# Convolution in quarters instead of halves, and a later place for projections and sums in a linear attention, in a twelve-layer kernel

## What was changed

In the linear attention the next row's `wq` projection moves from step 1 to step 2 and its `wv` projection from step 2 to step 3; on VectorE the residual addition moves from before the masks of step 2 to behind the masks and the reciprocal of step 2, and the sums of the taps move from step 3 of one row to step 1 of the next (the skip term likewise, from step 3 of the row with number 5 to step 1 of row 6).

In the convolution each 128 outputs are made in four quarters of 32 instead of two halves of 64, so each matmul takes 32 columns of the band instead of 64, and there are 1024 of them instead of 512. Two quarters read the flipped tokens as they lie (`tiles`), the other two read a copy that is moved by half a tile (`moved`). The tokens are flipped twice, once as a whole and once in halves of 64, so there are 16 flip matmuls instead of 8; a bank is used for two of the four blocks. Each sequence is copied out of PSUM in three copies instead of five.

```diff
--- before.py
+++ after.py
@@ -2008,36 +2008,26 @@
 
 
 
+
     nc = c.nc
     L, W = TAPS, D // TAP_GROUPS
     PER_BANK = BLK // NT
+    tiles = c.xT[:].rearrange("p k n -> p (k n)").rearrange("p (t d) -> p t d", d=D)
     with ExitStack() as stack:
         sb = c.tiles(stack, "L2a")
         band = [sb(f"band{g}", [P, W, L]) for g in range(TAP_GROUPS)]
-        window = sb("window", [P, 2, NT, D])
-        first, second = window[:, 0], window[:, 1]
+        moved = sb("moved", [P, B, TB + 1, D])
         stats, mv, rstd, floor = sb("stats", [P, NT, 6]), sb("mv", [P, NT, 2]), sb("rstd", [P, NT, 2]), sb("floor", [P, 1])
         xn = [sb(f"xn{i}", [P, 4, D]) for i in range(2)]
-        flip = sb("flip", [P, P])
-        by_row = lambda a: a.rearrange("p (r t) d -> p r t d", t=TB)
-        BY_DVE = (3, 6)
-
-        def take(eng, copy, r):
-
-            eng.wait_ge(sig("flipped"), r + 1)
-            bank = c.banks[r][:].rearrange("p (t d) -> p t d", t=TB)
-            ts = slice(TB * r, TB * r + TB)
-            copy(first[0:96, ts, :], bank[0:96])
-            copy(first[96:128, TB * r + 1, :], bank[96:128, 0])
-            copy(second[64:128, ts, :], bank[0:64])
-            copy(second[32:64, ts, :], bank[96:128])
-            return copy(second[0:32, TB * r, :], bank[64:96, 1])
-
+        flip = sb("flip", [P, 2, P])
+        low, high = slice(0, P // 2), slice(P // 2, P)
+        flip_bank = lambda n, kind, i: c.banks[n % 2 * 4 + 2 * kind + i]
+        of_halves = lambda n, i, half: flip_bank(n, 1, i)[half, :].rearrange("p (t d) -> p t d", t=TB)
         sig = Signals(nc, "L2a")
         with nc.Block() as block:
             @block.sync
             def _(sp):
-                sp.dma_start(flip[:], c.dram["flip"]).then_inc(sig("flip"), 16)
+                sp.dma_start(flip[:], c.dram["flips"]).then_inc(sig("flip"), 16)
                 rows = c.tap_rows.tensor
                 for g in range(TAP_GROUPS):
                     sp.dma_start(band[g][:], bass.AP(rows, g * 3 * L * W, [[1, P], [3 * L, W], [1, L]])).then_inc(sig(f"band{g}"), 16)
@@ -2046,8 +2036,8 @@
 
             @block.gpsimd
             def _(pool):
-                nc.gpsimd.memset(by_row(first)[96:128, :, 0, :], 0.0).then_inc(sig("edges"), 1)
-                nc.gpsimd.memset(by_row(second)[0:32, :, 1, :], 0.0).then_inc(sig("edges"), 1)
+                nc.gpsimd.memset(moved[high, :, 0, :], 0.0).then_inc(sig("edges"), 1)
+                nc.gpsimd.memset(moved[low, :, TB, :], 0.0).then_inc(sig("edges"), 1)
 
             @block.vector
             def _(dve):
@@ -2065,21 +2055,19 @@
                     if n:
                         dve.wait_ge(sig("rstd"), n)
                         if n >= 3:
-                            dve.wait_ge(sig("flipped"), 2 * (n - 2))
+                            dve.wait_ge(sig("flipped"), n - 2)
                         for t in range(4 * n - 4, 4 * n):
                             last = vec.tensor_scalar(xn[(n - 1) % 2][:, t % 4, :], c.x[:, t, :], mv[:, t, 0:1], rstd[:, t, 1:2], ALU.subtract, ALU.mult)
                         last.then_inc(sig("normed"), 1)
-                        if n >= 2:
-                            for r in BY_DVE:
-                                if r // 2 == n - 2:
-                                    take(dve, vec.tensor_copy, r).then_inc(sig("windows_dve"), 1)
-                for r in BY_DVE:
-                    if r // 2 == NBLK - 1:
-                        take(dve, vec.tensor_copy, r).then_inc(sig("windows_dve"), 1)
+                for n in range(NBLK // 2, NBLK):
+                    dve.wait_ge(sig("flipped"), n + 1)
+                    for i in range(2):
+                        vec.tensor_copy(moved[high, 2 * n + i, 1:TB + 1, :], of_halves(n, i, high)).then_inc(sig("moved_dve"), 1)
                 for q in range(8):
                     dve.wait_ge(sig("convolved"), q + 1)
                     xs = c.x[:, :, q * PER_BANK:(q + 1) * PER_BANK]
                     vec.tensor_tensor(xs, xs, c.banks[q][:].rearrange("p (d t) -> p t d", t=NT), ALU.add)
+
             @block.scalar
             def _(act):
                 a = nc.scalar.activation
@@ -2091,8 +2079,14 @@
                     act.wait_ge(sig("log_var"), n + 1)
                     a(rstd[:, ts, 1], rstd[:, ts, 0], ACT.Exp, scale=-0.5).then_inc(sig("rstd"), 1)
 
-                def copy(out, bank):
-                    return a(out, bank, ACT.Copy)
+                def take(n):
+                    act.wait_ge(sig("flipped"), n + 1)
+                    for i in range(2):
+                        b = 2 * n + i
+                        a(tiles[:, TB * b:TB * b + TB, :].rearrange("p t d -> p (t d)"), flip_bank(n, 0, i)[:], ACT.Copy).then_inc(sig("moved_act"), 1)
+                        a(moved[low, b, 0:TB, :], of_halves(n, i, low), ACT.Copy).then_inc(sig("moved_act"), 1)
+                        if n < NBLK // 2:
+                            a(moved[high, b, 1:TB + 1, :], of_halves(n, i, high), ACT.Copy).then_inc(sig("moved_act"), 1)
 
                 nc.scalar.preload_act_table_set("natural_log_exp_and_others")
                 act.wait_ge(sig("floor"), 1)
@@ -2101,29 +2095,36 @@
                 for n in range(NBLK):
                     if 2 <= n + 1 < NBLK:
                         root(n + 1)
-                    for r in (2 * n, 2 * n + 1):
-                        if r not in BY_DVE:
-                            take(act, copy, r).then_inc(sig("windows_act"), 1)
+                    take(n)
 
             @block.tensor
             def _(pe):
                 pe.wait_ge(sig("flip"), 16)
                 for n in range(NBLK):
                     pe.wait_ge(sig("normed"), n + 1)
-                    for i in range(2):
-                        nc.tensor.matmul(c.banks[2 * n + i][:], flip[:], xn[n % 2][:, 2 * i:2 * i + 2, :].rearrange("p t d -> p (t d)"),
-                                         start=True, stop=True).then_inc(sig("flipped"), 1)
-                pe.wait_ge(sig("windows_act"), B - len(BY_DVE))
-                pe.wait_ge(sig("windows_dve"), len(BY_DVE))
+                    if n >= 2:
+                        pe.wait_ge(sig("moved_act"), 6 * (n - 1))
+                    for kind in range(2):
+                        for i in range(2):
+                            last = nc.tensor.matmul(flip_bank(n, kind, i)[:], flip[:, kind, :],
+                                                    xn[n % 2][:, 2 * i:2 * i + 2, :].rearrange("p t d -> p (t d)"), start=True, stop=True)
+                    last.then_inc(sig("flipped"), 1)
+                as_it_lies = lambda d: tiles[:, :, d]
+                before = lambda d: moved[:, :, 0:TB, d]
+                behind = lambda d: moved[:, :, 1:TB + 1, d]
+                quarters = [(before, 1), (as_it_lies, 0), (as_it_lies, 1), (behind, 0)]
+                pe.wait_ge(sig("moved_act"), 5 * NBLK)
+                pe.wait_ge(sig("moved_dve"), NBLK)
                 pe.wait_ge(sig("edges"), 2)
                 for d in range(D):
                     g, j = divmod(d, W)
                     if j == 0:
                         pe.wait_ge(sig(f"band{g}"), 16)
                     at = d % PER_BANK * NT
-                    for half in range(2):
-                        last = nc.tensor.matmul(c.banks[d // PER_BANK][half * L:(half + 1) * L, at:at + NT], band[g][:, j, :],
-                                                window[:, half, :, d], start=True, stop=True)
+                    for q, (window, half) in enumerate(quarters):
+                        taps = band[g][:, j, half * L // 2:(half + 1) * L // 2]
+                        last = nc.tensor.matmul(c.banks[d // PER_BANK][q * L // 2:(q + 1) * L // 2, at:at + NT], taps, window(d),
+                                                start=True, stop=True)
                     if d % PER_BANK == PER_BANK - 1:
                         last.then_inc(sig("convolved"), 1)
         sig.clear()
@@ -2496,11 +2497,11 @@
                         if gi == 1 and r:
                             pe.wait_ge(sig("cT"), TB * r)
                             tokens(d_ring, wo, cT)
-                        if gi == 1 and r + 1 < ROWS:
+                        if gi == 2 and r + 1 < ROWS:
                             pe.wait_ge(sig("sliced"), 2 * (r + 2))
                             features(r + 1, a_ring, wq, xb)
-                        if gi == 2 and r + 1 < ROWS:
                             tokens(d_ring, wk, cb[(r + 1) % 2])
+                        if gi == 3 and r + 1 < ROWS:
                             features(r + 1, a_ring, wv, cb)
                     pe.wait_ge(sig("cT"), TB * ROWS)
                     tokens(d_ring, wo, cT)
@@ -2644,8 +2645,6 @@
                     keys(0)
                     for u in range(total):
                         r, gi = divmod(u, STEPS)
-                        if gi == 2 and r:
-                            add(r - 1)
                         if gi == 3 and r + 1 < ROWS:
```

(11 more changed lines are left out.)

## What the kernel has to compute

```python
x = x + _L0_xattn_ref(_layernorm(x), ctx_1024, ctx_1024, Wq, bq, Wk, bk, Wv, bv, Wo, bo)
# in it, with _feat(x) = elu(x) + 1 on the projected queries and keys:
def step(carry, xs):
    Si, Zi = carry
    q, k, v = xs
    Si = Si + jnp.einsum('bhd,bhk->bhdk', k, v)
    Zi = Zi + k
    num = jnp.einsum('bhd,bhkd->bhk', q, Si)
    Vi = num / (q * Zi + EPS_CAUSAL)
    return ((Si, Zi), Vi)
```

```python
A_powers = A_bar[None, :, :] ** powers
K = jnp.einsum('md,ldk,dk->lk', C, A_powers, B)        # 64 taps x 256 features
conv_full = jnp.fft.irfft(Uf * Kf[None], n=n, axis=1)
start = (L - 1) // 2
y = conv_full[:, start:start + seq_len, :]
y = y + D[None, None, :] * u
```

## Baseline

| quantity | before |
|---|---|
| time, median of 3 runs | 3510.15 us (3502.78 to 3511.3) |
| time of the profiled execution | 3502.78 us |
| span of the profiled execution | 3501.0 us |
| mean granted TensorE clock | 0.908 |
| TensorE matmul busy | 2900.1 us (83%) |
| VectorE busy | 2012.8 us (57%) |
| ScalarE busy | 1666.0 us (48%) |

### Its profile

The page is one execution under the profiler, slowest core; times in us unless marked ns, Lnnn a source line. Parts: engine busy times, 40 slices in busy tenths (PEclk is TensorE's granted clock), DMA queues, the critical chain, the costliest instruction groups (busy, mean ns, idle before and its releaser), DMA issues. The chain is left out here.

```text
span 3501.0 us, 57019 instructions
## 1 busy us (share of the span) xinstructions
PE 2900.1 (83%) x20189; PEld 2131.5 (61%) x20189; DVE 2012.8 (57%) x5015; ACT 1666.0 (48%) x3702; POOL 541.5 (15%) x530
## 2 busy tenths in 40 slices
PE   6999999999878788488799673587898969996897
PEld 5777777776667567355566431476695545554685
DVE  6776677667579423688666669636112663334323
ACT  6766666666442222366566537123333335554221
POOL 2111011110122332000000000000210003333422
PEclk8999999999989799699899887757998989999799
DMA  3111111111000468200000000051895010001386
GB/s 127 46 37 37 37 46 43 31 37 43 31 23 2 152 224 281 67 1 2 27 8 8 28 0 0 8 90 61 302 345 180 1 53 26 26 26 40 143 279 208
DMA packets 143176, 273.53 MB, mean 78 GB/s; under 512 B 50576, under 2 KB 105104, under 8 KB 138032
## 3 DMA queue, kind: packets, MB, share of 16 engines
q1 hardware_dynamic: 126544, 237.60, 21.1%
q0 software_dynamic: 8688, 23.78, 1.8%
q10 hardware_dynamic: 7664, 8.51, 0.7%
HBM read 222.11 MB, written 47.74 MB: 77 GB/s over the span
## 5 line engine op out<-in xcount | busy, mean ns | idle before, releaser
L3004 ACT ACTIVATE L0a_ex<-bank,L0a_nb 128x128 f32<-128x128 f32 x512 | 145.2, 367 | 123.3 <-PE bank L2933 122.8
L1430 POOL TENSOR_TENSOR L3x_p<-L3x_p,L3x_rsum 128x512 f32<-128x512 f32 x128 | 130.6, 1040 | 415.4 <-DVE L3x_rsum L1501 415.4
L3270 DVE TENSOR_TENSOR L0a_ru<-bank,L0a_um 128x512 f32<-128x512 f32 x128 | 88.1, 689 | 176.1 <-PE bank L2925 161.6
L1483 DVE CUSTOM_DVE_ANT_0 L3x_s<-bank,L3x_bias 128x512 f32<-128x512 f32 x128 | 87.0, 681 | 177.7 <-PE bank L1259 177.7
L3261 DVE SCALAR_TENSOR_TENSOR L0a_xf<-L0a_xc,L0a_conv,L0a_xf 128x256 f32<-128x256 f32 x432 | 178.6, 481 | 9.2 <-ACT L0a_xf L3066 7.7
L3182 POOL TENSOR_TENSOR L0a_sum_sq<-L0a_sum_sq,L0a_sq 128x512 f32<-128x512 f32 x56 | 73.6, 1314 | 695.0 <-ACT L0a_sq L3101 695.0
L2847 PE MATMUL bank<-x_feat,L0a_wx 128*128 128x256 f32 x576 | 137.8, 390 | 3.7 <-ACT L0a_xc L3053 3.7
L2933 PE MATMUL bank<-L0a_ru,L0a_vm 128*128 128x512 f32 x256 | 135.7, 613 | 0.0
L2890 PE MATMUL bank<-x_feat,L0a_wz 128*128 128x256 f32 x512 | 118.8, 382 | 8.8 <-DVE L0a_yacc L3361 6.2
L1483 DVE CUSTOM_DVE_ANT_0 L1x_s<-bank,L1x_bias 128x256 f32<-128x256 f32 x256 | 92.9, 419 | 56.3 <-PE bank L1259 41.1
L2847 PEld LDWEIGHTS bank<-x_feat,L0a_wx 128*128 128x128 f32 x576 | 108.3, 194 | 24.8 <-issue 7.0
(11 more groups left out here) (707 smaller groups left out, 7577.8 us busy)
## 6 DMA issues: line engine op xcount, KB each, us to landing
L2f_wt<-in_L2f_w SPq DMA_DIRECT2D x23, 2180.0 KB, 9.6
L0f_wt<-in_L0f_w SPq DMA_DIRECT2D x39, 898.0 KB, 6.4
L3f_wt<-in_L3f_w SPq DMA_DIRECT2D x39, 768.0 KB, 5.7
L0a_wx<-in_L0a_wx SPq DMA_DIRECT2D x72, 256.0 KB, 3.1
L0a_wz<-in_L0a_wz SPq DMA_DIRECT2D x32, 512.0 KB, 4.4
L2a_band<-conv_taps SPq DMA_DIRECT2D x4, 2048.0 KB, 21.5
context_keys_values<-L2f_zeros ACTq DMA_DIRECT2D x32, 256.0 KB, 4.4
L0f_xs<-rows_by_expert SPq DMA_DIRECT2D x39, 128.5 KB, 3.5
```

Of the source, the lines that this page charges most:

```text
L1430: nc.gpsimd.tensor_tensor(p_, p_, rsum[g // n % 2][:, g % n, :].to_broadcast([P, NK]), ALU.mult).then_inc(sig("divided"), 1)
L1483: ins = vec.tensor_tensor_reduce(out=s[:, at:at + nk], in0=bank[:, at:at + nk], in1=bias[r % 2][:, e, :], scale=-scale, scalar=3e38, op0=A ...
L3004: last = a(ex[g % 3][:, j, b * P:(b + 1) * P], bank[:, at:at + P], ACT.Exp, bias=nb[r % 2][:, b, h:h + 1])
L3270: rv.empty(vec.tensor_tensor(ru[g % 2][:], bank[:].rearrange("p (j t) -> p j t", j=2), um[:].unsqueeze(1).to_broadcast([P, 2, T]), ALU.mult))
```

## Forecast, written ahead of the run

The prediction took the order on TensorE and VectorE to set each linear attention row's time, with v awaited last. It summed 3510 + 21 (late v) + 4 (flips) + 0 (convolution) = 3535 us, range 3500 to 3590 us.

## Measured

New time over old: 1.0144, so slower.

| | before | after |
|---|---|---|
| median of the runs | 3506.47 us (3498.59 to 3511.3) | 3556.89 us (3548.32 to 3563.17) |
| ratio, 95% interval | | 1.0144 [1.0114, 1.0175] |
| span of the profiled execution | 3501.0 us | 3553.3 us |

A forecast was written before the change was run, and what follows sets the result against it.

The forecast's parts named there:

- the case that the convolution doubles: Convolution: if the price belongs to each matmul record, twice the records double its time, +55 us; no separate chance given.
- this term: Linear attention: the late addition delays wk, then v by 3 to 5 us; 3 us for each of seven rows, +21 us.
- The flips: Convolution layer, token flips: twice as many passes on TensorE, saved copies no longer set the end; +4 us.
- The convolution itself: Matmuls with the taps, 54.8 us before: 2048 records with 32 columns cost the same as 1024 with 64; +0 us.
- its third case: Convolution: four quarters overlap in four parts of the array where two halves did, halving its time, -27 us.

## Afterwards

### Why the prediction was right about slower and wrong about the sizes

The prediction gave 3535 us with a range of 3500 to 3590 us; 3556.89 us was measured, 50 us above the kernel before. The way was foreseen; that the time lies in the range is in part luck. The range reached up to 3590 us for the case that the convolution doubles, which did not happen, and what filled it was a loop that cost twice the forecast, pauses of TensorE in the convolution that no case had, and a gain in layers that the change does not touch.

**The cause of the slowdown: the residual addition frees its PSUM bank too late.** The prediction said that the wk projection must wait until VectorE has read the output projection out of the bank that both share, and that this read now stands behind the masks and the reciprocal. That is what happened. In the changed kernel TensorE waited for the addition in six rows for 21.3 us; before, only one weight load did, for 0.2 us. With the addition alone put back, the loop of the linear attention went from 192.2 to 164.8 us (147.4 before), and the kernel to 3530.14 us. With the addition alone moved in the kernel before, the loop went from 147.4 to 183.2 us. With the projections already late, moving the addition too took the loop from 161.0 to 173.8 us. So it costs 13 to 36 us in the loop, by what stands beside it. Of the parts put back by themselves it is the largest: the late wq and wv together, and the sums of the taps in step 1, take 18.6 and 18.4 us of the loop, and the parts overlap, since the three add up to 64.4 us where the loop lost 44.8. Made one after the other (projections, addition, sums), the moves cost 13.6, 12.8 and 18.4 us. But the sums cost that much only ahead of a late addition, whose wait they lengthen; with the addition in its old place they cost 3.8 us (164.8 us against 161.0 us).

**The size of this term was the wrong step.** The prediction took 3 us for each of seven rows, 21 us; the loop lost 44.8 us, 6.4 us for each of seven. It had found 3 to 5 us for the delay of v and then took off a part, as falling into time that VectorE filled before. In one row of the trace the masks of step 2 begin at 1053.98 us and the last copy of v ends 13.2 us behind that; before, it ended 6.8 us behind the start of the addition, which stood in their place. So v came 6.4 us later: 3.1 us because wk starts later behind the masks (as foreseen), 1.7 us for the scores and the weighing of step 3 that now run ahead of wv (foreseen in kind), and 1.5 us because wk itself took 3.43 us where it took 1.99 before. The loop lost the same 6.4 us a row on average, so hardly anything of the delay can have been hidden. The last part was not foreseen: the prediction used the durations of a kernel whose TensorE was kept busy. In the changed one TensorE stands idle for 4.3 us in each of four rows, and behind each of these waits wk ran mostly at the low clock, 3.4 to 3.8 us. The loop spent about 50 us at the low level instead of 20 (mean clock 0.87 over 192.2 us, 0.93 over 147.4 us), and the same 1584 matmul records took 147.7 us instead of 132.9. With the sums of the taps put back, the waits were 2.0 us each and wk took 1.99 us behind five of the six. The Trainium skill, page "TensorE: Matmul & The Clock Gate", section "Loop structure matters more than you think", says that whether matmuls stay at the fast clock is decided by the loop nest. The rows of this loop agree: wk took 3.78 us behind a wait of 4.29 us and 1.99 us behind one of 2.03 us.

**A second thing was left out of that step.** The prediction followed v to the first scores of the next row and stopped there. That part of the path held: these scores start 0.14 to 0.19 us after the last copy of v in every row, and TensorE's idle time ahead of them grew from 5.4 to 17.0 us. But the exponential of the keys stands behind v on ScalarE, so the keys came late as well: VectorE waited 26.8 us in eight rows for it, 2.7 us before. And the sums of the taps were said only to move. They moved into the chain between the masks of step 1 and the addition, where they lengthen TensorE's wait from 2.0 to 4.3 us in four rows, and putting them back alone made the loop 18.4 us shorter, although they are only 2.3 us long in four rows.

**The flips: right in size, not in every step.** The prediction took 4 us for twice as many flip matmuls with fewer copies. From the first instruction of the convolution layer to its first band matmul it took 27.5 us instead of 24.1, 3.4 us more. TensorE was busy for 18.3 us there and not for 25, at a mean clock of 0.80 instead of 0.68, as the prediction had allowed. But the copies out of PSUM, said no longer to set the end, still do: the first matmul with the taps waited 2.1 us for ScalarE's last copy, 3.0 us before.

**The convolution itself: right about the array in its third case, wrong about the time.** The prediction took no change for the convolution, with a doubling of its 54.8 us and a halving as the other cases. In bursts the quarters ran 14 ns apart, against 53.5 ns for the halves, so twice the records would have taken 29 us of TensorE instead of 54.8: the four parts of the array do overlap. But the stage took 63.4 us, 8.6 us more, since TensorE idled 30.1 us in 16 pauses that ended on nothing the profile shows, with 128 pairs between two pauses and one 16 KB instruction packet at each: it ran out of instructions, by all that the trace shows. None of the three cases had this. With the convolution alone changed TensorE idled 31.3 us in the same way, and the kernel took 3518.51 us, ratio 1.0052. That the packets are what ends the pauses is read from their times and sizes and not shown by a run: no kernel that changes their supply was run. The Trainium skill, page "Runtime: NRT & Kernel Launch", section "Instruction fetch mechanics", says that instructions are fetched in blocks of 16 KiB, 256 of them, which the bursts of 128 pairs confirm, and that the cost of crossing a block is mostly hidden; in this stage the measurement says otherwise, 1.6 us or more at each. On the overlap of the parts the Trainium skill, page "TensorEngine Tiling (Array Packing)", section "Key Properties", says that tiles can load weights and multiply in parallel, and the 14 ns agree.

**What was not foreseen at all: 6.6 us came back.** Between the linear attention and the convolution nothing was changed, yet those layers took 6.6 us less (1111.3 us, 1117.9 before). Most of it is at the start of the next layer, whose 32 transposes of the tokens (tile view, ns min/median/max, first and last start) ran at the low clock before and partly at the high one after. Before:

```profile
L498 PE MATMUL bank<-ident,L0f_xn x32: 421/421/475, 1165.9 to 1179.4; 128*128 128x128 f32 x32
```

After:

```profile
L498 PE MATMUL bank<-ident,L0f_xn x32: 272/285/476, 1211.7 to 1220.1; 128*128 128x128 f32 x32
```

That is 13.5 us against 8.4 us from the first start to the last for the same work, 5 us. Over the eight traces of this case, the same stretch from the first instruction behind the linear attention to the first of the convolution layer took from 1103.3 us (with the addition alone moved) to 1118.0 us (with the sums put back), with the same code throughout. So a change in the loop comes with several us more or less behind it, and what decides them is open. This is why the times of the whole kernels and of the loops above do not agree to the microsecond.

### What to carry to other kernels

Look up which later write needs the bank that an operation reads: an addition that nobody waits for can still hold the next row's projection, and here moving it behind 3.7 us of other work, with nothing else changed, cost 36 us in an 8-row loop and 22 us in the whole kernel. Where a change gives TensorE a new wait, price the work behind it at the low clock too, not only with the durations that the busy kernel shows: here that held for waits of 3.5 us and more, and mostly not for those of 2.0 us. When small matmuls are split further, compare the time of 256 instructions with the spacing of the instruction packets in the profile: where the 256 instructions would have taken TensorE less than about 3.5 us, it ran in bursts with pauses here, at 3.5 to 4.0 us for each 256; where they took it 6.8 us, there was no pause.

### What the runs showed of the hardware that was not expected

- TensorE's instructions arrived in packets of 16 KB, 3.4 to 4.0 us apart in the stage of the convolution (13 packets in 50 us, so 3.8 us on average). While the taps were still being loaded by DMA at 218 GB/s, the two pauses were 3.5 and 5.0 us instead of 1.6 to 2.2.
- Pairs of a weight load of 32 columns and a matmul of 16 columns in float32 started 14 ns apart in a burst when the four column parts of the array took turns, at either level of the clock; pairs with 64 columns in two parts started 53.5 ns apart at the low level.
- Moving the residual addition and the projections wq and wv together cost less (26.4 us in the loop) than the sum of moving each alone (35.8 and 13.6 us): the late wq fills about half of the wait of wk for the addition (2.03 us left of 3.5 to 4.0).
- Behind a wait of 4.29 us the eight matmuls of wk took 3.43 to 3.78 us, and behind one of 2.03 us mostly 1.99 us.
